# Gate block 7 and the first half's maxima one slot later in the last phase, and a shorter wait before the down projection

### What does this kernel compute?

```python
def _L3_cond_ref(x, t, ...):
    def _attention(x, Wq, Wk, Wv, Wo):      # 16 heads of 16
        ...
        attn = jnp.einsum('blhd,bmhd->bhlm', q, k) / scale
        p = jax.nn.softmax(attn, axis=-1)
        o = jnp.einsum('bhlm,bmhd->blhd', p, v).reshape(B, L, D)
        return o @ Wo.T

    def _swiglu(x, gate_w, hid_w, out_w):   # hidden width 1024
        return jax.nn.silu(x @ gate_w.T) * (x @ hid_w.T) @ out_w.T
    x = x + _attention(_tc_rmsnorm(x, t, g1w, g1b, b1w, b1b), Wq, Wk, Wv, Wo)
    return x + _swiglu(_tc_rmsnorm(x, t, g2w, g2b, b2w, b2b), gate_w, hid_w, out_w)
```

### Which lines change?

Gate block 7 moves from slot 7 to slot 8 on TensorE, ScalarE and VectorE. On TensorE the query projection of the next sequence, which stands in slot 7, thereby comes ahead of it. The maxima of the first half move from slot 9 to slot 10 on TensorE and ScalarE. The first part of the down projection (blocks 0 to 3, slot 9) waits for four gated blocks; the wait for all eight stands in slot 10, ahead of the maxima and of the second part.

```diff
--- before.py
+++ after.py
@@ -1095,8 +1095,8 @@
                         else:
                             pe.wait_ge(C.v_cut, i.n)
                         maxima(C, i.at(-1), 1, HI_BANK)
-                    if h in (2, 4, 6, 7) and i.has(-3):
-                        m = {2: 4, 4: 5, 6: 6, 7: 7}[h]
+                    if h in (2, 4, 6, 8) and i.has(-3):
+                        m = h // 2 + 3
                         pe.wait_ge(act_done, (i.n - 3) * HB + m)
                         gate_up(i.at(-3), m, LO_BANK)
                     if h == 3 and i.has(1) and not i.is_(0):
@@ -1129,7 +1129,7 @@
                                 last = mm(bank(HI_BANK, t), oT[:, 2 * k, t * P:t * P + P], Wo3[:, k, :],
                                           start=k == 0, stop=k == KB - 1)
                         last.then_inc(C.out_made, 1)
-                    if h == 9 and i.has(0):
+                    if h == 10 and i.has(0):
                         if i.has(-3):
                             pe.wait_ge(act_done, (i.n - 2) * HB)
                         elif i.has(-1):
@@ -1137,9 +1137,11 @@
                         maxima(C, i, 0, LO_BANK)
                     if h in (9, 10, 11, 12) and i.has(-3):
                         if h == 9:
-                            pe.wait_ge(act_done, (i.n - 2) * HB)
+                            pe.wait_ge(act_done, (i.n - 2) * HB - 4)
                             if i.has(-2):
                                 pe.wait_ge(C.pv_read, i.n * 2 - 2)
+                        if h == 10:
+                            pe.wait_ge(act_done, (i.n - 2) * HB)
                         t, first_m = (h - 9) // 2, (h - 9) % 2 * 4
                         for m in range(first_m, first_m + 4):
                             last = mm(bank(PV_BANK + 1, t), actT[:, m, t * P:t * P + P], Wdn[:, m, :],
@@ -1344,11 +1346,11 @@
                         normed(i.at(1))
                     if h in (5, 7) and i.has(1) and not i.is_(0):
                         high(C, i.at(1), int(h == 5), None)
-                    if h in (0, 2, 4, 6, 7) and i.has(-3):
-                        gate_half(i.at(-3), {0: 3, 2: 4, 4: 5, 6: 6, 7: 7}[h], LO_BANK)
+                    if h in (0, 2, 4, 6, 8) and i.has(-3):
+                        gate_half(i.at(-3), h // 2 + 3, LO_BANK)
                     if h == 9 and i.has(-2):
                         squares(x4, ss4, x4_done, i.n - 1, sq4_done, i.at(-2))
-                    if h == 9 and i.has(0):
+                    if h == 10 and i.has(0):
                         maxima_cut(C, i, 0, LO_BANK)
                     if h == 11 and i.has(0):
                         act.wait_ge(C.v_made, i.n + 1)
@@ -1751,8 +1753,8 @@
                         head_max(C, i, h)
                     if h in (5, 7) and i.is_(-1):
                         low_parts(C, i.at(1), int(h == 5))
-                    if h in (0, 2, 4, 6, 7) and i.has(-3):
-                        gated(i.at(-3), {0: 3, 2: 4, 4: 5, 6: 6, 7: 7}[h], LO_BANK)
+                    if h in (0, 2, 4, 6, 8) and i.has(-3):
+                        gated(i.at(-3), h // 2 + 3, LO_BANK)
                     if h in (2, 3, 4) and i.has(-2):
                         for stage in {2: (0,), 3: (1, 2), 4: (3,)}[h]:
                             normalise(C, i.at(-2), 1, stage)
```

### What did one profiled run look like?

The page is one execution under the profiler, slowest core; times in us unless marked ns, Lnnn a source line. Parts: engine busy times, 40 slices in busy tenths (PEclk is TensorE's granted clock), DMA queues, the critical chain, the costliest instruction groups (busy, mean ns, idle before and its releaser), DMA issues.

```text
span 1883.1 us, 30984 instructions
## 1 busy us (share of the span) xinstructions
PE 1641.3 (87%) x9842; PEld 1265.3 (67%) x9843; DVE 844.4 (45%) x1940; ACT 781.8 (42%) x1581; POOL 514.8 (27%) x825
## 2 busy tenths in 40 slices
PE   5688889898729999999999936799989999999987
PEld 3456556666418888888888823577767777777765
DVE  6577777788740000000000035456555556565542
ACT  1356656666502222222222214455444444545431
POOL 2325545555340000000000024333333434332000
PEclk7899999999969999999999967899999999999999
DMA  5554445454441222121221144333222232332100
GB/s 152 164 133 134 127 125 135 127 143 134 142 148 37 84 81 86 39 81 33 86 86 33 38 112 137 94 81 77 77 77 77 77 84 76 85 88 65 32 10 13
DMA packets 130742, 169.93 MB, mean 90 GB/s; under 512 B 15024, under 2 KB 106944, under 8 KB 129856
## 3 DMA queue, kind: packets, MB, share of 16 engines
q1 hardware_dynamic: 108624, 120.51, 24.1%
q0 software_dynamic: 12208, 38.55, 6.1%
q10 hardware_dynamic: 9792, 9.44, 1.4%
HBM read 108.65 MB, written 55.59 MB: 87 GB/s over the span
## 4 chain that ended last, share of the span: by engine, by line
PE 70%; DVE 8%; issue 7%; ACT 4%; DMA 3%; POOL 2%; SPq 1%; ACTq 0%; DVEq 0%; POOLq 0%
PE ps L1045 13%; PE ps L1070 12%; PE ps L1054 7%; PE ps L1036 6%; PE ps L1145 6%; PE ps L739 6%; PE ps L858 4%; PE ps L844 4%; PE ps L834 3%; PE ps L873 2%; PE ps L893 2%; PE ps L1129 2%; DVE mx L1518 1%; DMA Qst<-qk_parts 1%; DMA oT<-oT 1%
## 5 line engine op out<-in xcount | busy, mean ns | idle before, releaser
L1518 DVE TENSOR_REDUCE mx<-ps 128x2 f32<-128x512 f32 x512 | 349.0, 689 | 193.6 <-PE ps L834 169.6
L1227 ACT ACTIVATE pr<-ps 128x512 f32<-128x512 f32 x512 | 296.0, 599 | 111.3 <-PE ps L844 100.1
L1070 PE MATMUL ps<-xnT,ew 128*128 128x256 f32 x1024 | 251.6, 390 | 42.0 <-DVE hid L1724 27.8
L1045 PE MATMUL ps<-hid,ew 128*128 128x256 f32 x1152 | 255.3, 380 | 1.3 <-ACT hid L1302 1.2
L834 PE MATMUL ps<-Kst,Qst 96*128 96x256 bf16 x1024 | 202.9, 281 | 54.2 <-DVE mx L1518 27.1
L1705 DVE TENSOR_TENSOR ey<-ps,eb 128x512 f32<-128x512 f32 x36 | 24.9, 692 | 500.8 <-PE ps L1054 500.8
L1070 PEld LDWEIGHTS ps<-xnT,ew 128*128 128x128 f32 x1024 | 186.4, 192 | 85.7 <-DVE hid L1724 39.3
L1045 PEld LDWEIGHTS ps<-hid,ew 128*128 128x128 f32 x1152 | 216.0, 190 | 30.9 <-ACT hid L1302 3.0
L844 PE MATMUL ps<-Qst,Kst 120*128 120x256 bf16 x1024 | 201.0, 278 | 28.8 <-ACT pr L1227 26.9
L844 PEld LDWEIGHTS ps<-Qst,Kst 120*128 120x128 bf16 x1024 | 89.1, 99 | 113.3 <-ACT pr L1227 40.1
L834 PEld LDWEIGHTS ps<-Kst,Qst 96*128 96x128 bf16 x1024 | 98.0, 100 | 83.8 <-DVE mx L1518 32.0
(11 more groups left out here) (234 smaller groups left out, 2212.5 us busy)
## 6 DMA issues: line engine op xcount, KB each, us to landing
qk_parts<-parts SPq DMA_DIRECT2D x64, 384.0 KB, 2.7
Kst<-qk_parts SPq DMA_DIRECT2D x64, 192.0 KB
Qst<-qk_parts SPq DMA_DIRECT2D x64, 192.0 KB
ex<-expert_in SPq DMA_DIRECT2D x37, 256.0 KB, 2.7
expert_out<-ey ACTq DMA_DIRECT2D x36, 256.0 KB, 2.1
Kst<-qk_parts SPq DMA_DIRECT2D x64, 128.0 KB
Qst<-qk_parts SPq DMA_DIRECT2D x64, 128.0 KB
ew<-in_W POOLq DMA_DIRECT2D x16, 512.0 KB, 6.8
```

What stands on the lines that cost most here:

```text
L1045: last = mm(bank(2 + m, 0), w2[:, k, m * P:m * P + P], hid[:, 0, k, :], start=k == 0, stop=k == MB - 1)
L1070: last = mm(bank(b, u), Wgu[:, k, lo:lo + P], n2T[:, k, :], start=k == 0, stop=k == KB - 1)
L1227: go(pr[:, h % 8, :, :].rearrange("p a s -> p (a s)"), bank(T_BANK + h % 2), ACT.Exp, scale=SCALE).then_inc(a.exp_done, 1)
L1518: v.reduce_max(mx[:, :, h], two(S_BANK + h % 2), axis=AX).then_inc(a.s_max, 1)
```

### How long did it take before?

| | |
|---|---|
| time, median of 3 | 1882.77 us (1882.38 to 1884.42) |
| the profiled execution | 1885.44 us, span 1883.1 us |
| TensorE matmul busy (PE) | 1641.3 us, 87% |
| weight load busy (PEld) | 1265.3 us, 67% |
| VectorE busy (DVE) | 844.4 us, 45% |
| ScalarE busy (ACT) | 781.8 us, 42% |
| GpSimd busy (POOL) | 514.8 us, 27% |
| chain that ended last | PE 70%, DVE 8%, issue 7%, ACT 4%, DMA 3% |
| the last phase | about 1192 to 1883 us of the span |

### What was expected?

TensorE was taken to set the pace in the last phase; 11.3 us from 12 rounds, about 0.44 us from the next and 1 to 1.5 us once sum to about 13 us, giving 1870 us, range 1864.5 to 1877.

### Faster or slower?

Faster: a run takes 0.94% less time than it did.

With the change the kernel takes 1864.91 us (1864.27 to 1866.26) against 1883.6 us before, measured beside it: a ratio of 0.9906, interval 0.989 to 0.9922, so 18.7 us less, between about 14.7 and 20.7.

A forecast was written before the change was run, and what follows sets the result against it.

The forecast's parts named there:

- The wait goes in the full rounds: At gate block 7: TensorE would come near 1462.7, some 1.2 us after the bank is free, so its 0.94 us goes.
- The price of the wait, 0.94 us: TensorE's idle time before gate block 7: 0.94 us saved in each of 12 rounds that still project, 11.3 us.
- The rounds without a projection: After the projecting rounds: about 0.44 us in the next one; 1 to 1.5 us once from the last rounds' down blocks.
- Nothing takes it back: The maxima's bank is used again for the transposes two slots later, after several microseconds of matmuls, so no loss was seen.
- The rival: ScalarE's copy of the maxima, one slot later, makes TensorE wait 1.87 us in 13 rounds: 1895 us; slower given 0.05.

### Why the prediction held, and where its sum was short

**Main cause.** The kernel went from 1883.6 to 1864.91 us because TensorE, which sets the pace, no longer stops before gate block 7 in the twelve full rounds. With block 7 moved by itself the kernel took 1867.2 us against 1884.81, and the full round fell from 43.58 to 42.37 us, exactly as with the whole change; with the maxima and the down projection's wait changed and block 7 left in its slot, the round stayed at 43.58 us and the time at 1881.03.

**The wait goes in the full rounds: right.** The prediction had block 7 come about 1.2 us after its bank is free. In the trace after, block 6 is gated at 1451.85 us and block 7 starts at 1452.97, 1.1 us later and without idle time. That it is the projection that fills the gap was tested: with all slots as before and only the query projection put ahead of block 7, the round was 42.37 us as well, and the kernel took 1869.43 us against 1884.81.

**The price of the wait, 0.94 us: too small.** This is the term of the sum that failed: 12 rounds at 0.94 us are 11.3 us, and the rounds gave 12 times 1.21, or 14.5 us. The 0.94 us is idle time counted from the end that the record gives to the last matmul. But matmuls overlap: one of 256 columns is recorded at 0.38 us and the next starts 0.22 us after it. Counted from start to start, the slot before block 7 took 1.55 us (1459.95 to 1461.50) where a flowing one takes 0.44, which is 1.11 us lost; and block 7 after the wait took 1.83 us to the next start (1461.50 to 1463.33), not 1.73: 0.10 us more. That is 1.21 us. A run with only half of the projection (four matmuls) put ahead of block 7 showed the difference by itself: the recorded ends left 0.07 us of idle time before block 7, yet the round was 42.71 us, 0.34 us more than with the whole projection ahead (42.37). Again 0.27 us (0.34 less 0.07) went beyond the idle time, and the stop could be read only from the starts and from the idle time of the weight loads.

The Trainium skill, in "Perfetto Trace Analysis", section "Per-instruction lifecycle", says that a matmul's end in the profile is estimated, not observed. The run with half of the projection ahead agrees, with a stop of 0.34 us a round and 0.07 us of idle time by the recorded ends. For the 0.10 us the Trainium skill, in "TensorE: Matmul & The Clock Gate", Part 2, says that in a stream the filling for one matmul overlaps the draining of the one before, and that weights are loaded ahead. The traces agree as to the loads: in a flowing gate block the first load starts 0.10 us ahead of its matmul (1448.53 and 1448.63 after), behind the wait both start together (1461.68 with half of the projection ahead). Why block 7 takes the 0.10 us longer is not shown.

The price of the wait accounts for 3.2 (12 times 0.27) of the 5.7 us by which the gain of 18.7 us exceeded the forecast sum of about 13. The time, 1864.91 us, came out only 0.4 us above the lower end of the range given, 1864.5 to 1877.

**The rounds without a projection: right in kind.** The prediction gave about 0.4 us for the first of them and 1 to 1.5 us once for the down projection that no longer waits for block 7 in the last round. The trace shows 0.44 and 0.22 us in the first two, and about 1.7 us at the end, where a wait of 1.39 us before the down projection is gone. With only the maxima and the down projection's wait changed that stretch was as short (30.9 us), with only block 7 moved it was as long as before (32.5). Where the wait at block 7 was only shortened (0.94 to 0.50 us in the first of these rounds) the gain equals the shortening; the extra 0.27 us was won where the wait went entirely.

**Nothing takes it back: right.** The rival was that ScalarE's copy of the maxima, 1.87 us and one slot later, would hold TensorE up. In the rounds with a gate block 7 no new wait appears. One wait did move, in the round before the first of them: TensorE waited there 1.47 us for an exponential and 4.77 us for the rows that it transposes at the end of the round, and with the maxima later 6.37 us for those rows alone. From the projection of that round to the transposes it is 19.29 us before and 19.25 us after, so nothing was lost or won.

**What is left.** The rounds and the end account for 16.9 of the 18.7 us, inside the interval of 14.7 to 20.7. The spans of the two traces differ by 20.4 us, 3.5 more than those 16.9. The phase's first transposes, which stand some 100 us ahead of the 1192 us given above for its start, came 3.3 us earlier after (1092.67 against 1096.00 us), ahead of everything that the change touches; in the six kernels that were traced, all the same up to there, they came anywhere from 1092.67 to 1101.81 us. From there to the first gate block it took 1.4 us longer (115.73 against 114.30), in which the two waits for loads of Qst came to 18.1 us instead of 16.3. In the first and the fifth full round 0.8 us each went beyond the 1.21. In these two the granted clock stood for a stretch at 1.2 GHz, the lower of its two levels, around long waits of TensorE (4.77 and 2.85 us before, 6.37 and 2.99 after); its mean over the first was 0.97 of full after and 0.95 before, over the fifth 0.97 and 0.93. The six traces differ as much whatever their change: the fifth round lay 5.9 to 7.6 us above a steady one, 7.3 before and 6.5 after. I take all this for spread between executions; it was not separated further.

### What carries over to other kernels?

Price a stop of TensorE from the start of the last group before it to the start of the group behind it, less what that group takes in flow, and add what the group behind it takes longer; here the idle time in the matmul's row gave 0.94 of 1.21 us. When two matmul groups share a PSUM bank, put independent matmuls between them until the start of the second comes clearly after its release, and look at the idle time of the weight loads to see whether it does. Order within a slot can be enough: swapping two groups gave the same round as moving one on three engines.

### What did the runs show of the hardware?

With four matmuls of the projection ahead of the block, a stop that left 0.07 us of idle time by the recorded ends of the matmuls still cost 0.34 us each round. Matmuls of 128 x 256 in f32 start 0.22 us apart and are recorded at 0.38 us each, so 0.16 us of a stop hides in that overlap; and the eight matmuls behind a stop took 1.83 us to the next start, against 1.73 in flow.
